# Graph attention layer on one core: four sign rows traded between ScalarE and VectorE, W loaded first, the last remainders on GpSimd, late row sums in f16, and the first sums begun before the last projection

## The chip, the cores and the metric

The kernel runs on one core of a Trainium2 chip. The metric is the device time of one execution in microseconds (us), as a median over runs. The core has TensorE (PE in the profile, its weight loads PEld), VectorE (DVE), ScalarE (ACT), GpSimd (POOL) and SyncE (SP, which here only issues loads and stores). Each engine works through its own list in order and waits on semaphores.

## The reference

x is 4096 x 128 in f32, adj 4096 x 4096 in int32 with about one entry in 500 set, W 128 x 128, a1 and a2 vectors of 128.

```
h   = maximum((x - mean(x)) / sqrt(var(x) + 1e-5), 0)
Wh  = h @ W;  s1 = Wh @ a1;  s2 = Wh @ a2
e   = leaky_relu(s1[:, None] + s2[None, :], 0.2)
att = softmax(where(adj > 0, e, -9e15), axis=1)
out = x + elu(att @ Wh)
```

## The kernel before, in words

The exponential of a leaky ReLU is one product of a factor of the row and a factor of the column where s1 + s2 is positive, and another such product where it is negative. So the softmax needs no 4096 x 4096 exponentials: it is two masked sums over the columns. The sums "A" (`sum_a`) take the neighbours of negative sign, the sums "B" (`sum_b`) the others. Wh times its factor is kept as two f16 parts, a high part (written by ScalarE, `high`, L935) and a remainder (L400 on GpSimd, L611 on VectorE for the last group), side by side in `Y`, so each sum is one matmul with 258 columns.

**Tiling.** The 4096 nodes are 8 groups of 4 slots of 128. As columns, a group's 4 slots pass through a pipeline once ("the head"): row statistics (L431, L436), transposition on TensorE (`turn_h`, `turn_x`), ReLU and copy on ScalarE (`store_hT`, L915), projection with W and with W a1, W a2 (`project`, L1111), reading of s1 and s2 (`read_s12`), the exponential factors on ScalarE (`factors`, L930), the products on VectorE (`scale_rows`, L487), the high part, the remainder, and the row sum (`sum_rows`, L1100). The row sum, weighted by the inverse factor, is the mean of Wh that a node without neighbours gets. As rows, each group then goes through 8 halves r of 16 slots ("the sums"): 4 tiles b of 128 nodes by 2 halves hf of the columns. A half is 32 matmuls of 258 columns. Group 0 takes its halves in another order, (0,0), (1,0), (0,1), (1,1), then (2,0) and so on; r = 4 is thus the first half of tile 2.

**Masks.** Per half VectorE turns the adjacency into 0/8 codes (`code_edges`, L452) and makes the two masks out of it and the signs of s1 + s2: `mask_b` (L460) and `mask_a` (L464). The signs come from ScalarE, one ACTIVATE per slot and group of rows (L920), 32 per group; four slots of each half of group 0 come from VectorE (`first_signs`, L500). The masks of halves 2 and 3 of group 0 are made in two parts: the quarter of slots 16 to 23 (`quarter_masks`) and, once all 32 signs are there, slots 24 to 31 (`masks_behind_quarter`, L527, L531).

**Ends of tiles.** When a tile's B sums are done, ScalarE scales them (`scale_sums`, L987), VectorE adds the A sums (`add_sums`, L638), and only then may TensorE start the tile that uses the same PSUM bank: `wait_for_half` waits for `sums_read`. Half r = 4 of group 0 waits so for tile 0.

**Order.** All order is written out by hand. Each engine's list: head for groups 0 to 7, group 0 of the sums, a branch on a flag (`choose_path`: whether the factors stay in range), a loop over groups 1 to 6, group 7. In the head ScalarE's signs of group 0 are spread over places given by three tables, `BEHIND_FACTORS`, `BEHIND_COPY` and `BEHIND_HIGH`. Before group 0 is over, ScalarE has in its list: `high(7)`, 3 signs, the row factors E (L975, L978), 10 signs of group 1, `scale_sums(0, 0)`, 2 signs, `scale_sums(0, 1)`, 12 signs, `scale_sums(0, 2)`, 8 signs. VectorE sums the rows of groups 6 and 7 itself (L779, L796, L799), and TensorE adds them over partitions (L1210).

**Loads.** SyncE loads x and the adjacency. ScalarE issues a1 and a2 (L902), then W (L903). The chip's first work on W is a square on ScalarE (L906), its sum on TensorE (`p_ssq`, L1070), the products W a1 and W a2 on VectorE (L543, L546), which wait also for a1 and a2 spread over the partitions by TensorE (L1067), and their spreading on ScalarE (`warep`, L910).

Of the kernel before, what the change touches and what calls it, by code (L numbers as in the profile page):

```python
# [6 lines left out]
def build(nc, x, adj, adjT, W, a1, a2, out):  # L7
# [6 lines left out]
    N, D = x.shape  # L14
# [46 lines left out]

    DVE_SIGNS = 4
    ACT_SIGNS = HS - DVE_SIGNS

# [5 lines left out]
    with ctx:  # L70
# [53 lines left out]
        invf = sb("invf", [P, G, B], f32)  # L124
        meanS = sb("meanS", [P, C], f32)
# [46 lines left out]
        PX = PT[:, 0, :]  # L172

# [45 lines left out]
        rows_step = sem("rows_step")  # L219
# [70 lines left out]

        def last_rows(k):

            return prod[:, (G - 2 + k) % RING, :, 0, 0:D]
# [64 lines left out]
        def _(pool):  # L358
# [36 lines left out]
            for g in range(G - 1):  # L395
# [6 lines left out]
                if g + AHEAD < G:  # L402
                    invert_std(g + AHEAD)

# [16 lines left out]
            with pool.Else():  # L421
                pool.wait_ge(y_ready, S - B)
                pool.wait_ge(rows_loaded, 16)
                pool.sem_inc(g_enter, 1)

        @block.vector
        def _(dve):
# [140 lines left out]
            for g in range(G):  # L568
# [195 lines left out]
            def group(w, last):  # L764

                for r in range(1, GH):
                    step(w, r, last)
                if not last:
                    step(w + 1, 0, False)

# [3 lines left out]

            dve.wait_ge(y_ready, S)
            for k in range(2):
                dve.wait_ge(prod_ready, G - 1 + k)
                dve.wait_ge(inv_ready, G - 1 + k)
# [3 lines left out]
            dve.wait_ge(mean_summed, G - 2)  # L782
# [12 lines left out]
            dve.wait_ge(rows_step, 2)  # L795
            dve.tensor_tensor(last_rows(0), last_rows(0), last_rows(1), ALU.add).then_inc(rows_step, 1)  # L796
            for k, n in enumerate((2, 1)):
                dve.wait_ge(rows_step, 3 + k)
                dve.tensor_tensor(last_rows(0)[:, 0:n, :], last_rows(0)[:, 0:n, :], last_rows(0)[:, n:2 * n, :],  # L799
# [502 lines left out]
```

## Time and profile before

| | us |
|---|---|
| runs, median of 3 (lowest to highest) | 277.24 (276.87 to 277.67) |
| profiled execution | 278.07 |
| its span | 276.4 |
| TensorE busy | 265.9 (96%) |
| VectorE busy | 246.1 (89%) |
| ScalarE busy | 192.5 (70%) |
| GpSimd busy | 43.5 (16%) |

The span is the time from the profile's first to its last record; the execution's own time is 1.67 us more. The granted TensorE clock is 0.993 of full speed over the span. The shares are means over two stages that differ: the head, to about 38 us, and the sums. Idle time of an engine that nobody waits for costs nothing, so the stretches and the waits say more than these shares.

### The profile page before, as it was taken

Reading aid. Unit: us, or ns where it says so; the run is one execution under the profiler, and the core shown is the slowest. Engines: PE = TensorE matmul, PEld = TensorE weight load, DVE = VectorE, ACT = ScalarE, POOL = GpSimd, SP = SyncE. Lnnn points to the kernel's source line nnn. Section 1 sums busy time; section 2 is a strip of 40 time slices with the busy share of each in tenths; the row PEclk is TensorE's granted clock in tenths of the full one; section 3 lists DMA queues with packets and bytes.
Section 4 is the critical chain, followed back from the end, with each engine's and each line's share of the span. In section 5 each row is a group of like instructions: output and inputs, shape, how many; then the busy total and the mean of one; then the engine's idle time right before and its main releaser. Section 6 shows DMA issues by size and latency. Waiting matters only on the chain.

```text
span 276.4 us, 6634 instructions
## 1 busy us (share of the span) xinstructions
PE 265.9 (96%) x2303; PEld 231.5 (84%) x2303; DVE 246.1 (89%) x501; ACT 192.5 (70%) x335; POOL 43.5 (16%) x68
## 2 busy tenths in 40 slices
PE   7999999899899999999999999999999999999991
PEld 5888988788788888888888888888888888888880
DVE  4799999999799999987999789978997899789983
ACT  2589997997999877787778777877787778001020
POOL 4389992110000100010001000100010000100000
PEclk9999999999999999999999999999999999999997
DMA  7999808089988897888788868898888878100100
GB/s 216 418 437 429 339 0 306 0 302 420 413 311 321 331 376 285 322 337 289 285 311 337 299 273 303 308 337 303 289 318 330 301 249 330 81 2 0 40 19 26
DMA packets 7527, 73.19 MB, mean 265 GB/s; under 512 B 903, under 2 KB 1557, under 8 KB 3029
## 3 DMA queue, kind: packets, MB, share of 16 engines
q1 hardware_dynamic: 6624, 69.47, 66.7%
q0 software_dynamic: 736, 3.42, 3.2%
q8 instruction: 10, 0.16, 0.2%
q10 hardware_dynamic: 148, 0.07, 0.1%
q14 instruction: 9, 0.07, 0.1%
HBM read 70.85 MB, written 2.11 MB: 264 GB/s over the span
## 4 chain that ended last, share of the span: by engine, by line
PE 81%; DVE 10%; issue 4%; DMA 2%; ACT 1%; DVEq 1%; ACTq 0%
PE PR L1131 18%; PE TP L1127 18%; PE PB L1131 18%; PE PA L1127 17%; DVE V L452 3%; DVE BT L460 2%; DMA BT<-in_W 2%; PE PB L1100 2%; PE TP L1091 2%; PE TP L1090 2%; PE PJ L1111 1%; PE PT L1111 1%; DVE V L464 1%; PE PA L1122 1%; PE PJ L1062 1%
## 5 line engine op out<-in xcount | busy, mean ns | idle before, releaser
L920 ACT ACTIVATE T_mem<-s1row,s (+1 forms) x248 | 156.2, 710 | 2.7 <-issue 2.3
L1127 PE MATMUL PA<-Y,V 128*128 128x258 f16 x512 | 115.4, 272 | 1.8 <-issue 1.0
L1131 PE MATMUL PB<-Y,BT 128*128 128x258 f16 x512 | 115.5, 273 | 0.0
L1127 PE MATMUL TP<-Y,V 128*128 128x258 f16 x512 | 113.7, 272 | 0.0
L1131 PE MATMUL PR<-Y,BT 128*128 128x258 f16 x512 | 113.6, 273 | 0.0
L452 DVE TENSOR_SCALAR V<-adj_sb 128x2048 uint8<-128x2048 int32 x64 | 78.8, 1231 | 12.9 <-PE PR L1131 8.8
L1127 PEld LDWEIGHTS PA<-Y,V 128*128 128x128 fp8e4 x512 | 50.1, 98 | 9.6 <-issue 2.3
L1127 PEld LDWEIGHTS TP<-Y,V 128*128 128x128 fp8e4 x512 | 50.1, 98 | 7.4 <-issue 0.2
L1131 PEld LDWEIGHTS PB<-Y,BT 128*128 128x128 fp8e4 x512 | 49.5, 97 | 7.5
L1131 PEld LDWEIGHTS PR<-Y,BT 128*128 128x128 fp8e4 x512 | 49.5, 97 | 7.5
L460 DVE TENSOR_TENSOR BT<-V,T_mem 128x512 int32<-128x512 int32 x62 | 42.8, 691 | 1.7 <-ACT T_mem L920 1.5
L464 DVE TENSOR_TENSOR V<-V,BT 128x512 int32<-128x512 int32 x62 | 43.2, 696 | 0.3
L418 POOL DMA_DIRECT2D out<-scratch x7 | 7.6, 1091 | 193.2 <-DVE scratch L672 193.2
L987 ACT ACTIVATE WhM<-PR,E 128x258 f32<-128x258 f32 x16 | 7.6, 472 | 24.1 <-PE PR L1131 24.0
L987 ACT ACTIVATE WhM<-PB,E 128x258 f32<-128x258 f32 x16 | 7.6, 473 | 22.4 <-PE PB L1131 22.4
L400 POOL TENSOR_TENSOR Y<-WhM,Y 128x258 f16<-128x258 f32 x28 | 21.6, 803 | 0.0
L996 ACT ACTIVATE scratch<-scratch 128x128 f32<-128x128 f32 x4 | 1.2, 310 | 15.2 <-DVE scratch L694 12.2
L374 POOL TENSOR_TENSOR rstd<-rstd,minushalf 128x4 f32<-128x4 f32 x8 | 10.1, 1268 | 0.6
L431 DVE BATCH_NORM_STATS2 stats<-x_sb 128x6 f32<-128x128 f32 x32 | 6.9, 277 | 3.6 <-DMA x_sb<-in_x 3.6
L935 ACT ACTIVATE Y<-WhM 128x1032 f16<-128x1032 f32 x8 | 8.5, 1068 | 1.7 <-DVE WhM L487 1.6
L1091 PE MATMUL TP<-negident,mv 128*128 128x128 f32 x48 | 9.3, 275 | 0.0
L1090 PE MATMUL TP<-ident,x_sb 128*128 128x128 f32 x48 | 9.3, 275 | 0.0
(131 smaller groups left out, 187.5 us busy)
## 6 DMA issues: line engine op xcount, KB each, us to landing
adj_sb<-in_adjT SPq DMA_DIRECT2D x30, 2048.0 KB, 7.8
adj_sb<-in_adjT SPq DMA_DIRECT2D x4, 1024.0 KB, 10.2
x_sb<-in_x SPq DMA_DIRECT2D x8, 256.0 KB, 4.8
out<-scratch POOLq DMA_DIRECT2D x7, 256.0 KB, 3.1
s1row<-s_rows POOLq DMA_DIRECT2D x1, 1536.0 KB, 10.7
out<-scratch SPq DMA_DIRECT2D x4, 64.0 KB, 2.2
BT<-in_W ACTq DMA_DIRECT2D x1, 64.0 KB, 4.5
BT<-in_a ACTq DMA_DIRECT2D x2, 0.5 KB
```

Source lines behind the costliest of these rows:

```text
L374: pool.tensor_tensor(rstd[:, slots(w)], rstd[:, slots(w)], minushalf[:, slots(w)], ALU.pow).then_inc(rstd_ready, 1)
L400: pool.tensor_tensor(Y[:, g * B + b, :, C:2 * C], prod[:, g % RING, b], Y[:, g * B + b, :, 0:C], ALU.subtract).then_inc(y_ready, 1)
L452: dve.tensor_scalar(V[:, r % R, :], adj_sb[:, b, hf * HC:(hf + 1) * HC], 0.0, float(EDGE), ALU.is_gt, ALU.mult).then_inc(v_ready, 1)
L460: dve.tensor_tensor(half_words(BT, r), half_words(V, r), signs, ALU.bitwise_and).then_inc(bt_ready, 1)
L464: dve.tensor_tensor(half_words(V, r), half_words(V, r), half_words(BT, r), ALU.bitwise_xor).then_inc(at_ready, 1)
L920: act.activation(T8[:, (w + 1) % 2, s, :], s1row[:, bass.ds(w * GC, GC)], ACT.Sign, bias=s12[:, s, 1:2]).then_inc(signs_ready, count)
L935: act.activation(y_half(g, 0), prod[:, g % RING], ACT.Copy).then_inc(high_ready, 1)
L987: act.activation(partB[:, b, :], PB[b % 2][:, 0:2 * C], ACT.Copy, scale=E[:, 1, bass.ds(w * B + b, 1)]).then_inc(partB_ready, 1)
L1090: nc.tensor.matmul(TP[:, b * P:(b + 1) * P], x_sb[:, s, :], ident[:, :], start=True, stop=False)
L1091: t = nc.tensor.matmul(TP[:, b * P:(b + 1) * P], mv[:, s, 0:1].to_broadcast([P, P]), negident[:, :], start=False, stop=True)
L1127: return nc.tensor.matmul(PA[b % 2][:, 0:2 * C], fp8_slot(V, r, s % HS), Y[:, s, 0, :], start=s == 0, stop=s == S - 1)
L1131: return nc.tensor.matmul(PB[b % 2][:, 0:2 * C], fp8_slot(BT, r, s % HS), Y[:, s, 1, :], start=s == 0 and not beside, stop=s == S - 1)
```

## The change

ScalarE issues W before a1 and a2. `warep` for a1 is spread after `store_hT(0)`, and `factors(0)` stands before `store_hT(1)`. TensorE turns h of group 0 slot by slot. All 32 signs of group 0's second half come from ScalarE but VectorE's four of the first half (seven signs behind `high(7)` where there were three); VectorE makes four signs of group 1 (slots 28 to 31), behind the masks of half (1,0), and ScalarE's first stretch of signs of group 1 is 8 and not 10. GpSimd makes the remainders of group 7 too. The row sums of groups 5, 6 and 7 are no longer f32 matmuls and VectorE additions: GpSimd splits the inverse factors into two f16 parts and TensorE sums `Y` against them, 12 matmuls of 258 columns behind half r = 4; VectorE copies the 2 x 258 result, and TensorE spreads it in 2 matmuls. 14 matmuls of half r = 0 stand ahead of `project(7)`. The transposes of s1 and of the extremes (L1201, L1202) go from behind the quarters to behind half r = 2. `step(1, 1)` of VectorE stands ahead of the branch.

```diff
+    LATE = 3
+    EARLY = 7
...
-            for g in range(G - 1):
+            for g in range(G):
                 pool.wait_ge(high_ready, g + 1)
...
+            late = invf[:, G - LATE:G, :].rearrange("p g b -> p (g b)")
+            pool.wait_ge(inv_ready, G)
+            pool.tensor_scalar(late, late, 2.0 ** 14, MAX_F16, ALU.mult, ALU.min).then_inc(pieces_step, 1)
+            pool.wait_ge(pieces_step, 1)
+            pool.tensor_copy(inv16[:, :, 0], late).then_inc(pieces_step, 1)
+            pool.wait_ge(pieces_step, 2)
+            pool.tensor_tensor(inv16[:, :, 1], late, inv16[:, :, 0], ALU.subtract).then_inc(pieces_step, 1)
...
             negate_s2(7)
+            masks_behind_quarter(2)
+            masks_behind_quarter(3)
...
-            first_signs(7, 2)
-            dve.wait_ge(high_ready, G)
-            dve.wait_ge(y_ready, S - B)
-            dve.tensor_tensor(y_half(G - 1, 1), prod[:, (G - 1) % RING], y_half(G - 1, 0),
-                              ALU.subtract).then_inc(y_ready, B)
-            dve.wait_ge(dve_signs, 2 * DVE_SIGNS)
-            masks_behind_quarter(2)
-            masks_behind_quarter(3)
...
-            dve.wait_ge(y_ready, S)
-            for k in range(2):
-                ...
-                dve.tensor_tensor(last_rows(k), last_rows(k), per_slot(invf[:, G - 2 + k, :], D), ALU.mult).then_inc(rows_step, 1)
             dve.wait_ge(e_ready, 1)
...
-            dve.tensor_tensor(last_rows(0), last_rows(0), last_rows(1), ALU.add).then_inc(rows_step, 1)
-            for k, n in enumerate((2, 1)):
...
             choose_path()
+            dve.wait_ge(late_summed, 1)
+            dve.tensor_copy(rowsum[:, :], p_late).then_inc(rowsum_ready, 1)
             code_edges(0, 7)
...
             masks(1, 0)
+            dve.wait_ge(wh_done, G)
+            dve.wait_ge(row_done, ROWS)
+            first_signs(7, 2, 1)
             code_edges(1, 1)
...
+            dve.wait_ge(dve_signs, 2 * DVE_SIGNS)
+            step(1, 1, False)
 
             dve.wait_ge(flag_ready, 1)
...
+            act.dma_start(W_sb[:, :], W[:, :]).then_inc(w_loaded, 16)
             for a, v in enumerate((a1, a2)):
                 act.dma_start(a_row[0:1, a * D:(a + 1) * D], v.unsqueeze(0)).then_inc(a_loaded, 16)
-            act.dma_start(W_sb[:, :], W[:, :]).then_inc(w_loaded, 16)
...
-            BEHIND_HIGH = {2: (2, 3), 3: (6, 7), 4: (10, 11), 5: (18, 19), 6: (22, 23), 7: (25, 28)}
+            BEHIND_HIGH = {2: (2, 3), 3: (6, 7), 4: (10, 11), 5: (18, 19), 6: (22, 23), 7: (25, 32)}
 
             store_hT(0)
+            spread_wa(0)
             normalise(1)
+            factors(0)
             store_hT(1)
-            factors(0)
...
-            signs(1, 0, 10)
+            signs(1, 0, 8)
             act.wait_ge(e_ready, 1)
             scale_sums(0, 0, True)
-            signs(1, 10, 12)
+            signs(1, 8, 10)
             scale_sums(0, 1, True)
-            signs(1, 12, 24)
+            signs(1, 10, 24)
             scale_sums(0, RT, True)
-            signs(1, 24, S)
+            some_signs(24, S - DVE_SIGNS, 1)
...
-            keep_busy(PJ[:, 0, :], 4)
+            keep_busy(PJ[:, 0, :], 5)
             pe.wait_ge(a_loaded, 32)
             nc.tensor.matmul(PR[:, 0:2 * D], ones[0:1, :], a_row, start=True, stop=True).then_inc(a_spread, 1)
-            keep_busy(PJ[:, 0, :], 3)
...
+            def sum_late_rows():
+                pe.wait_ge(pieces_step, 3)
+                pe.wait_ge(y_ready, S)
+                for k in range(LATE * B):
+                    t = nc.tensor.matmul(p_late, inv16[:, k, :], Y[:, S - LATE * B + k, 0, :], start=k == 0,
+                                         stop=k == LATE * B - 1)
+                t.then_inc(late_summed, 1)
...
-            SUMMED = {3: (0,), 4: (1,), 5: (2,), 6: (3, 4), 7: (5,)}
+            SUMMED = {3: (0,), 4: (1,), 5: (2,), 6: (3, 4)}
...
+                if w == G - 1:
+                    wait_for_half(0, 0)
+                    for s in range(EARLY):
+                        sum_a(0, 0, s)
+                        sum_b(0, 0, s, True)
                 project(w)
...
                         nc.tensor.matmul(PX[:, 0:2], ones[0:2, :], mmD[:, :], start=True, stop=True).then_inc(mm_spread, 1)
+                        sum_late_rows()
                     if first and r == R + 2:
-                        nc.tensor.matmul(PX[:, 0:D], ones[:, :], last_rows(0)[:, 0, :], start=True,
-                                         stop=True).then_inc(last_mean_summed, 1)
+                        for k in range(2):
+                            t = nc.tensor.matmul(PX[:, 0:D], ones[0:2, :], rowsum[:, k * C:k * C + D], start=k == 0,
+                                                 stop=k == 1)
```

## Rows read from the trace of the kernel before

**Rows 1.** Stretch in mid-loop: busy us of PE, PEld, DVE, ACT, POOL; clock, DMA share, GB/s.

```profile
100.00:150.00 50.00, 50.00 (x449) 43.52 (x448) 45.94 (x78) 38.53 (x65) 1.93 (x2) 1.00 0.85 318
```

**Rows 2.** TensorE's waits, 36 to 277 us: waiter, releaser, total, times, longest.

```profile
PE PA L1127 <- issue: 1.0, 1, 1.0
PE PA L1127 <- DVE V L464: 0.8, 1, 0.8
PE PJ L1111 <- ACT T_mem L915: 0.5, 1, 0.5
```

**Rows 3.** TensorE in order of time, 36 to 74 us: start, us, instruction, idle before.

```profile
37.31 1.16 PE L1111 MATMUL PJ<-Wext,T_mem 128*128 128x130 f32 x8 [0.50 <-ACT T_mem L915]
...
54.03 0.27 PE L1127 MATMUL PA<-Y,V 128*128 128x258 f16 x1 [1.03 <-issue]
...
65.24 0.38 PE L1210 MATMUL PT<-WhM,ones 128*128 128x128 f32 x2
...
73.57 0.27 PE L1127 MATMUL PA<-Y,V 128*128 128x258 f16 x1 [0.80 <-DVE V L464]
```

**Rows 4.** ScalarE in order of time, 42 to 53 us.

```profile
42.90 1.08 ACT L935 ACTIVATE Y<-WhM 128x1032 f16<-128x1032 f32 x1 [1.61 <-DVE WhM L487]
43.88 1.93 ACT L920 ACTIVATE T_mem<-s1row,s 128x512 int8<-128x512 f32 x3
...
46.42 6.22 ACT L920 ACTIVATE T_mem<-s1row,s 128x512 int8<-128x512 f32 x10
52.55 0.46 ACT L987 ACTIVATE WhM<-PB,E 128x258 f32<-128x258 f32 x1
```

**Rows 5.** VectorE in order of time, 47 to 71 us.

```profile
47.86 0.42 DVE L527 TENSOR_TENSOR BT<-V,T_mem 128x256 int32<-128x256 int32 x1
...
52.04 1.29 DVE L779 TENSOR_TENSOR WhM<-WhM,invf 128x512 f32<-128x512 f32 x2
...
53.45 0.48 DVE L638 SCALAR_TENSOR_TENSOR WhM<-PA,E,WhM 128x258 f32<-128x258 f32 x1
...
70.99 0.69 DVE L460 TENSOR_TENSOR BT<-V,T_mem 128x512 int32<-128x512 int32 x1 [1.53 <-ACT T_mem L920]
```

**Rows 6.** GpSimd in order of time: its last remainders, and an early inverse root.

```profile
5.12 1.04 POOL L374 TENSOR_TENSOR rstd<-rstd,minushalf 128x4 f32<-128x4 f32 x1
...
33.66 9.77 POOL L400 TENSOR_TENSOR Y<-WhM,Y 128x258 f16<-128x258 f32 x12
```

**Rows 7.** The chain of waits, its first 13 us: start, us, what.

```profile
0.87 0.53 ACTq L902
...
1.69 4.52 DMA BT<-in_W
...
6.59 0.79 PE PB L1070 x2
7.39 0.85 PE PJ L1062 x4
8.24 0.85 PE TP L1081 x4
...
12.01 0.61 ACT T_mem L915
```

**Rows 8.** ScalarE in order of time, 8 to 12 us.

```profile
8.17 0.69 ACT L910 ACTIVATE warep<-ones,Wext 128x128 f32<-128x128 f32 x2 [1.63 <-DVE Wext L546]
9.13 0.60 ACT L915 ACTIVATE T_mem<-TP 128x512 f32<-128x512 f32 x1 [0.27 <-PE TP L1081]
9.62 1.64 ACT L941 ACTIVATE scratch<-x_sb,offset,rstd 128x128 f32<-128x128 f32 x4
```

**Rows 9.** VectorE in order of time, 6 to 8 us, and TensorE's first spreading.

```profile
3.53 1.22 PE L1067 MATMUL PR<-BT,ones 1*128 1x256 f32 x2
...
6.23 0.48 DVE L543 TENSOR_TENSOR BT<-BT,PR 128x128 f32<-128x128 f32 x2 [0.45 <-DMA BT<-in_W]
6.64 1.11 DVE L441 TENSOR_SCALAR scratch<-x_sb,mv,rstd 128x128 f32<-128x128 f32 x4
```

More of the change, by code:

```diff
@@ L764, in group @@
             def group(w, last):
-                for r in range(1, GH):
+                for r in range(2, GH):
                     step(w, r, last)
@@ L1132, in sum_b @@
                                         start=s == 0 and not beside, stop=s == S - 1)
-            turn_h(0)
-            keep_busy(PJ[:, 0, :], 2)
-            pe.wait_ge(hT_ready, 1)
-            pe.wait_ge(warep_ready, 1)
-            nc.tensor.matmul(p_s2, warep[:, 1, :], columns(0, SHIFT_COLS), start=True, stop=True).then_inc(s2_spread, 1)
-            project(0)
-            turn_h(1)
-            pe.wait_ge(scale_step, 3)
-            zero = ident[:, :].bitcast(mybir.dt.bfloat16)[0:1, 4:5]
-            nc.tensor.matmul(PB0[:, :], zero.to_broadcast([1, P]), zero.to_broadcast([1, 512]), start=True, stop=False)
-            project(1)
-            pe.wait_ge(negident_step, 2)
-            SUMMED = {3: (0,), 4: (1,), 5: (2,), 6: (3, 4), 7: (5,)}
-            for w in range(ROWS, G):
-                turn_x(w)
-                if w == ROWS:
-                    spread_s1(0)
-                for g in SUMMED.get(w, ()):
-                    sum_rows(g)
-                project(w)
-                if w == ROWS + 2:
-                    spread_s1(1)
             def wait_for_half(w, r):
@@ L1173, in wait_for_half @@
                 pe.sem_inc(half_started, 1)
+            turn_h(0)
+            keep_busy(PJ[:, 0, :], 2)
+            pe.wait_ge(hT_ready, 1)
+            pe.wait_ge(warep_ready, 1)
+            nc.tensor.matmul(p_s2, warep[:, 1, :], columns(0, SHIFT_COLS), start=True, stop=True).then_inc(s2_spread, 1)
+            project(0)
+            turn_h(1)
+            pe.wait_ge(scale_step, 3)
+            zero = ident[:, :].bitcast(mybir.dt.bfloat16)[0:1, 4:5]
+            nc.tensor.matmul(PB0[:, :], zero.to_broadcast([1, P]), zero.to_broadcast([1, 512]), start=True, stop=False)
+            project(1)
+            pe.wait_ge(negident_step, 2)
+            SUMMED = {3: (0,), 4: (1,), 5: (2,), 6: (3, 4)}
+            for w in range(ROWS, G):
+                turn_x(w)
+                if w == ROWS:
+                    spread_s1(0)
+                for g in SUMMED.get(w, ()):
+                    sum_rows(g)
+                if w == G - 1:
[3 more added lines that the diff above has]
+                        sum_b(0, 0, s, True)
+                project(w)
+                if w == ROWS + 2:
+                    spread_s1(1)
             def group(w, first, last):
@@ L1177, in group @@
                     b, hf = part(w, r)
-                    for j in range(HS // 2 if first and r in (2, 3) else 0, HS):
+                    begun = (EARLY, 0, HS // 2, HS // 2)[r] if first and r < R else 0
+                    for j in range(begun, HS):
                         s = hf * HS + j
@@ L1196, in group @@
                                 sum_b(rr, rr - 2, s)
+                    if first and r == 2:
                         pe.wait_ge(prod_ready, G - 1)
```

45 lines of the change are left out of this document (23 added, 22 removed).

## The prediction, on record before the changed kernel was run

> **What bounds the kernel now.** I read the stretches first. From 100 to 150 us TensorE is busy in all 50.00 us with 449 matmuls, so one matmul of 258 columns takes 50 / 449 = 0.111 us of issue time, a half of 32 takes 3.56, and VectorE (45.94) and ScalarE (38.53) have room [rows 1]. Then TensorE's waits behind 36 us: there are three in the whole rest of the run, of 1.0, 0.8 and 0.5 us [rows 2]. So after 38 us the time is the number of matmuls plus these waits, and all that can change the total is when the sums start, what is added to TensorE's list, and how the waits grow or go. The sizes in time order: `project(7)` starts at 37.31 after 0.50 of idle for the copy of h; half r = 4 of group 0 starts at 54.03; half (1,1) at 73.57 [rows 3]. Idle is counted from a modelled end, 0.27 behind the last issue, where the next issue was due at 0.11, so the last two cost 1.03 + 0.16 = 1.19 and 0.80 + 0.16 = 0.96 us of issue time.
>
> Who ends the wait of r = 4? It needs tile 0's sums read. ScalarE reaches `scale_sums(0, 0)` at 52.55, right behind a closed run of 10 signs, and ends it at 53.01 [rows 4]; VectorE, busy with L779 to about 53.3, then adds at 53.45 to 53.93 [rows 5]. Both were late by about the same. ScalarE is idle for 1.61 us only ahead of `high(7)`, which waits for VectorE's last product at 42.87, and works without a gap from 42.90 on [rows 4]. The place to look at is thus ScalarE's list from 42.90 on, since the change adds to it.
>
> **Part 1, the head.** Call X what the head gains. All times below are of the old trace, to be shifted by X. W is issued at 1.69 and lands 4.52 later, and what follows it is on the chain: 0.79 of sum of squares, 0.85 of filler, 0.85 of transposes [rows 7]. As first on the queue it is issued at 0.87, so by the same 4.52 it lands at 5.39, 0.82 sooner; transposes end at 9.09 - 0.82 = 8.27. VectorE's side: the normalisation (1.11) starts at 6.64 and can start at 6.16 at the earliest, when GpSimd's inverse root ends (5.12 + 1.04) [rows 6, 9]; that is 0.44 to 0.48 sooner, `warep` for a2 follows at 8.17 - 0.44 = 7.73, and ScalarE is free at 8.1. So `store_hT(0)` starts at 8.30 and not 9.13. Then comes the `warep` of a1, about 0.30 (the second of the two in 0.69) [rows 8], so group 1's normalisation starts at 8.30 + 0.49 + 0.30 = 9.09 and not 9.62, ends 0.53 sooner, and the next transposes and `store_hT(1)` (12.01 before) come some 0.6 sooner. `factors(0)`, now in front of it, takes about 0.5 while TensorE transposes. TensorE runs from there without a gap into the head's last group. X = 0.6. Bounds: the load may land sooner than its 4.52 since fewer loads are ahead of it, and VectorE's first product, freed from `store_hT(1)`, comes up to 1.4 sooner; if all of this went through, X would be 1.4. Below: if a1 and a2, now behind W, land with it at 5.4, L1067 (1.22) ends at 6.6 and L543 starts 0.4 later than now [rows 9]; X is then between -0.3 and 0.1.
>
> The Trainium skill ("DMA: Bandwidth & Descriptors", section on queues, rings and completion order) has the descriptors of one ring consumed in ring order, each of the 16 engines having one ring for ScalarE's loads. By that rule the two little rows stand behind W's packets and may land only with it, which is the first rival below; the old trace shows them landing at 3.5 from in front of W and can't show the other order.
>
> **Part 2, TensorE before r = 2.** `sum_rows(5)` goes (8 instructions of 0.111 = 0.89) and 14 sum matmuls (1.56) fill that and the 0.50 to 0.66 of wait before `project(7)`, which stays where it is, at 37.3. The sums are then 1.56 us ahead: r = 2's second part, reached before after 96 + 2 instructions behind 38.31, at 49.2, is reached at 47.8 (the quarter masks at 44.2 cost 0.3 of the lead, and the two transposes have moved). It needs masks made of all 32 signs. ScalarE's sign spacing is 6.13 / 10 = 0.613 [rows 4]. Seven signs behind 43.88 end at 48.2. VectorE waits for them, makes two operations of 0.42 [rows 5], and r = 2 starts at 49.2, where it started before. **The lead of 1.56 is lost there**, because four signs (2.45 us) went to the engine that is last. VectorE's freed time (L611, four signs) buys nothing: it stands in wait for ScalarE.
>
> GpSimd's share: group 7's remainders are 4 x 0.81 (9.77 / 12) [rows 6] from 44.0, so 47.2, and the three little f16 operations after it end by 48.2. Hidden by the same wait for the signs; r = 2 would see them only from 1.23 each on, and the f16 parts are needed at 58.9. Lower bound 3 us for the four, upper, with VectorE's masks in between, 5 (ready at 49.0): no cost either way.
>
> **Part 3, r = 4.** ScalarE: 48.2, E takes 46.42 - 45.72 = 0.70 as before, then 8 signs (4.9) to 53.8, where it was at 52.55: two signs more in all, 1.2 later. `scale_sums` 53.8 to 54.25, then VectorE's mean (0.2; it is no longer held by L779, so the 0.24 lost there is saved) and its add of 0.48, TensorE at 55.1 instead of 54.03: **+1.05**. TensorE gets there at 53.0, since r = 2 and r = 3 started as before, and waits 2.1.
>
> **Part 4, work added to TensorE.** 12 matmuls behind r = 4: 12 x 0.111 = **+1.34** (two-column weights; no such shape in the trace; lower bound, were they bound by weight loads alone, 0.5; upper 12 x 0.22 = 2.7 as an f32 pair; I take the spacing of the same 258 moving columns). L1210, one f32 matmul in 2 instructions, becomes 2 in 4: **+0.22** [rows 3]. Both stand on the path, since TensorE has no wait left from here. VectorE loses L779's 1.29 and the additions and gains a copy of 2 x 258 (between 0.3 and 0.5); the copy waits for the 12 matmuls at 60.3, and VectorE comes to it at 62.2: no cost.
>
> **Part 5, (1,1).** VectorE waited till 70.99 for mask (1,1), 1.53 after its last work [rows 5]; that is the branch and ScalarE's late signs. Now the step stands ahead of the branch. Behind add_sums(0, 2) at 65.1, which ScalarE's 14 signs (from 55.7, 8.6 us, plus 0.46) allow at 64.8, VectorE has code and masks of (1,0) 3.0, signs 1.7, code 1.2, mean 0.25, mask, code and mask 2.6: 73.9. TensorE needs it at 75.0 (r = 4 at 55.1, + 4 halves of 3.57 + 3.57 of (1,0) + 1.34 + 0.67 of small matmuls). The wait of 0.96 goes: **-0.96**. The branch (1.5) then stands ahead of mask (1,2), which ends at 77.7, TensorE coming at 78.6. The cover is 0.9.
>
> **Sum.** +1.05 + 1.34 + 0.22 - 0.96 = +1.65 behind the head, -0.6 in the head: +1.05 us. The profiled execution would be 278.07 + 1.05 = 279.1 us, its span 277.5. That execution is 0.83 above the median of the runs, so the median is 277.24 + 1.05 = 278.3 us.
>
> **Rivals.** *(a) a1 and a2 come with W.* The head gains nothing, X near -0.1: +1.75, 279.0 us. For it: they are now behind 128 rows of the same queue. Against: they are 1 KB, and their landing took 2 to 2.7 us.
>
> *(b) The head gives more.* X of 1.4 carried through: +0.25, 277.5 us. For it: VectorE's and ScalarE's first steps gain that much. Against: TensorE's own list in the head loses nothing before `sum_rows(5)`, and its one wait before the sums is of 0.50 [rows 3], so it can't take 0.8 more out of its waits.
>
> *(c) VectorE is the bound, and is relieved: faster.* VectorE's list before half (1,1) has hardly a hole, its masks are what every half waits for, and it loses over 3 us of work (L779 alone has 1.29 [rows 5]). The place is the masks behind the quarter and `scale_sums(0, 0)`. If ScalarE's 32nd sign came by 46.9 (I have 48.2), TensorE would keep its lead: -1.56 - 1.19 - 0.96 + 1.34 + 0.22 = -2.15, with X -2.75: 274.5 us. Each part of the lead kept counts. It decides from 1.3 us that ScalarE must be earlier against TensorE than the old rows have it. Against it: nothing in ScalarE's list ahead of `high(7)` is taken away, and `high(7)` waits for VectorE's product, whose list ahead of it is unchanged.
>
> *(d) GpSimd is late.* If the exclusive use of memory by VectorE's masks stretched the remainders to over 1.3 us each, r = 2 would start later still: 279.5 us. Against: the rows have 0.81, with masks beside them.
>
> **How the numbers follow.** The forecast, with X from 0.3 to 1.0, has 0.45; (a) 0.15, (b) 0.20, (c) 0.15, (d) 0.05. Under 0.3% (0.83 us) this kernel can't be told from no change; that is 276.4 to 278.1. Slower: (a), (d) and two thirds of the forecast, 0.50. Same: a third of the forecast and three quarters of (b), 0.30. Faster: (c) and a quarter of (b), 0.20. The range 276.6 to 279.3 holds all of the forecast, (a) and most of (b), and leaves out (d) and the greater part of (c). Within the forecast alone it is 277.9 to 278.6.
>
> **What would show it.** In the new trace, with the first `store_hT(1)` as the measure of X (12.01 before): the first sum matmul at 35.8 - X; ScalarE's seventh sign behind `high(7)` ending 5.3 us after that `high` starts, and VectorE idle until then, just ahead of the masks that were L527; a TensorE wait of about 1.2 ahead of r = 2's second part and one of about 2 ahead of r = 4, released in the end by ScalarE's scaling; 12 matmuls in 1.34; no wait at (1,1). I am wrong if ScalarE is not the last at r = 2 and r = 4, or if X is over 1.5.

## The result, and the profile after

The changed kernel takes 280.25 us (median of 8 runs, 280.07 to 281.06), the kernel before 277.46 in the same series (8 runs, 276.87 to 279.38): a ratio of 1.0105, 95% interval 1.0087 to 1.0124, so slower by 2.8 us. Run again in a later series it took 280.66 against 276.99 (1.0133, 1.0117 to 1.0148). The direction was forecast; the size was 1.05 us, and 280.25 lies beyond the range's end of 279.3. The profiled execution takes 280.26 us, its span is 278.6.

From the page, the kernel after (busy us, share of the span, instructions of each engine):

```profile
PE 266.1 (96%) x2305; PEld 231.0 (83%) x2305; DVE 245.3 (88%) x496; ACT 192.6 (69%) x335; POOL 48.8 (18%) x75
```

The same stretch as [rows 1], after (busy us of PE, PEld, DVE, ACT, POOL; clock, DMA share, GB/s):

```profile
100.00:150.00 50.00, 50.00 (x449) 43.52 (x448) 44.71 (x76) 38.37 (x65) 1.20 (x1) 1.00 0.83 305
```

Mid-loop it is the same kernel: 449 matmuls in 50.00 us. All that changed lies before it. TensorE's waits behind 36 us, after (waiter, releaser: total, times, longest):

```profile
PE PA L1146 <- issue: 1.9, 1, 1.9
PE PA L1146 <- DVE V L546: 1.3, 1, 1.3
PE PA L1146 <- DVE s1row L612: 0.4, 1, 0.4
PE PA L1146 <- DVE V L537: 0.2, 1, 0.2
```

The wait at (1,1) and the one before `project(7)` of [rows 2] are gone, the wait ahead of r = 4 is longer, and one of 1.3 stands ahead of r = 2, as forecast. TensorE in order of time, after (start, us, instruction, idle before):

```profile
4.57 1.22 PE L1078 MATMUL PR<-BT,ones 1*128 1x256 f32 x2 [0.60 <-DMA BT<-in_a]
...
6.30 1.06 PE L1073 MATMUL PJ<-ones 128*128 128x128 f32 x4
...
49.87 0.27 PE L1146 MATMUL PA<-Y,V 128*128 128x258 f16 x1 [1.33 <-DVE V L546]
...
55.70 0.27 PE L1146 MATMUL PA<-Y,V 128*128 128x258 f16 x1 [1.88 <-issue]
...
59.67 1.48 PE L1119 MATMUL PJ<-Y,inv 128*2 128x258 f16 x12
61.08 0.28 PE L1146 MATMUL PA<-Y,V 128*128 128x258 f16 x1
...
271.05 1.92 PE L1146 MATMUL TP<-Y,V 128*128 128x258 f16 x16
```

The first matmul of half r = 5 before:

```profile
58.00 0.28 PE L1127 MATMUL PA<-Y,V 128*128 128x258 f16 x1
```

ScalarE, after:

```profile
3.97 0.31 ACT L911 ACTIVATE BT<-BT 128x128 f32<-128x128 f32 x1 [0.54 <-DMA BT<-in_W]
...
11.45 0.57 ACT L923 ACTIVATE T_mem<-TP 128x512 f32<-128x512 f32 x1
...
43.45 1.08 ACT L945 ACTIVATE Y<-WhM 128x1032 f16<-128x1032 f32 x1 [1.61 <-DVE WhM L502]
44.43 4.38 ACT L928 ACTIVATE T_mem<-s1row,s 128x512 int8<-128x512 f32 x7
...
49.42 5.00 ACT L928 ACTIVATE T_mem<-s1row,s 128x512 int8<-128x512 f32 x8
54.33 0.45 ACT L998 ACTIVATE WhM<-PB,E 128x258 f32<-128x258 f32 x1
```

VectorE, after:

```profile
14.13 1.21 DVE L502 TENSOR_TENSOR WhM<-PJ,WhM 128x1024 f32<-128x1024 f32 x1
...
16.91 0.17 DVE L488 TENSOR_TENSOR s<-PT,rstd 128x8 f32<-128x8 f32 x1
...
18.05 0.52 DVE L498 TENSOR_TENSOR fr<-WhM,rstd 128x8 f32<-128x8 f32 x1
...
19.83 1.67 DVE L467 TENSOR_SCALAR V<-adj_sb 128x2048 uint8<-128x2048 int32 x1
...
28.32 2.93 DVE L515 TENSOR_SCALAR T_mem<-s1row,stats 128x512 int8<-128x512 f32 x4
...
42.19 1.23 DVE L502 TENSOR_TENSOR WhM<-PJ,fr 128x1024 f32<-128x1024 f32 x1
...
48.84 0.42 DVE L542 TENSOR_TENSOR BT<-V,T_mem 128x256 int32<-128x256 int32 x1 [2.42 <-ACT T_mem L928]
...
55.12 0.48 DVE L647 SCALAR_TENSOR_TENSOR WhM<-PA,E,WhM 128x258 f32<-128x258 f32 x1
```

The useful zero for reading the two traces side by side is the end of VectorE's last product, which releases `high(7)`: 42.87 before [rows 4], 42.19 + 1.23 = 43.42 after. Behind it:

- r = 2's second part starts at 49.87, that is 6.45 later; seven signs take 4.38 and VectorE has stood 2.42 us for them.
- r = 4 starts 55.70 - 43.42 = 12.28 later, before 54.03 - 42.87 = 11.16: **+1.12**. Who ends it is read as before: `scale_sums(0, 0)` at 54.33 right behind a closed run of 8 signs, VectorE's add at 55.12, the matmul at 55.70.
- The 12 late matmuls take 1.48. From r = 4 to r = 5 it is 5.38 (61.08 - 55.70) against 3.97 (58.00 - 54.03): **+1.41**.
- The small f32 matmuls (L1239) cost **+0.42**: 0.64 for four instructions, against 0.22 for two [rows 3].
- The wait at (1,1) is gone: **-0.96**.

That is +1.99 behind the product. The product itself comes 0.55 later, not 0.6 sooner. Together +2.54; the last group of matmuls (L1146, 271.05; 268.47 in the trace of before) is +2.58. (The span is only +2.2, since the last store landed some 0.4 sooner.) So the list behind the product behaves as the prediction had it, and the head does not. The experiments ask why, and check the other terms one by one.

### The profile page after: what moved, and what is told of

Its sections match the earlier page's. It is cut to its first block, busy times and chain, and to the rows that moved or that the text cites. A ratio compares the mean times of both kernels' runs of the same rounds, so it can differ in the third digit from the quotient of the medians.

```text
span 278.6 us, 6637 instructions
## 1 busy us (share of the span) xinstructions
PE 266.1 (96%) x2305; PEld 231.0 (83%) x2305; DVE 245.3 (88%) x496; ACT 192.6 (69%) x335; POOL 48.8 (18%) x75
## 4 chain that ended last, share of the span: by engine, by line
PE 83%; ACT 6%; DVE 5%; issue 3%; DMA 1%; ACTq 0%; DVEq 0%
PE PA L1146 20%; PE PB L1150 20%; PE PR L1150 20%; PE TP L1146 20%; ACT T_mem L928 3%; ACT Y L945 1%; DMA BT<-in_a 1%; DVE T_mem L515 1%; ACT WhM L940 1%; DVE fr L498 1%; DVE V L467 1%; PE PT L1130 1%; PE PJ L1073 1%; ACT T_mem L923 1%; PE PJ L1119 1%
## 5 line engine op out<-in xcount | busy, mean ns | idle before, releaser
L1146 PE MATMUL PA<-Y,V 128*128 128x258 f16 x512 | 115.4, 272 | 3.8 <-issue 1.9
L1146 PE MATMUL TP<-Y,V 128*128 128x258 f16 x512 | 113.7, 272 | 0.0
L1146 PEld LDWEIGHTS PA<-Y,V 128*128 128x128 fp8e4 x512 | 50.1, 98 | 12.2 <-issue 4.5
L1146 PEld LDWEIGHTS TP<-Y,V 128*128 128x128 fp8e4 x512 | 50.1, 98 | 7.4
L406 POOL TENSOR_TENSOR Y<-WhM,Y 128x258 f16<-128x258 f32 x32 | 26.2, 849 | 0.6 <-ACT Y L945 0.6
L380 POOL TENSOR_TENSOR rstd<-rstd,minushalf 128x4 f32<-128x4 f32 x8 | 8.9, 1113 | 0.6
```

Of the source, the lines that this page charges most:

```text
L380: pool.tensor_tensor(rstd[:, slots(w)], rstd[:, slots(w)], minushalf[:, slots(w)], ALU.pow).then_inc(rstd_ready, 1)
L406: pool.tensor_tensor(Y[:, g * B + b, :, C:2 * C], prod[:, g % RING, b], Y[:, g * B + b, :, 0:C], ALU.subtract).then_inc(y_ready, 1)
L1146: return nc.tensor.matmul(PA[b % 2][:, 0:2 * C], fp8_slot(V, r, s % HS), Y[:, s, 0, :], start=s == 0, stop=s == S - 1)
```

## The experiments

Each series was timed beside the kernel before: its medians were 277.05 (first), 277.24 (second), 277.05 (third), 276.99 (fourth). Every experiment has its ratio to before of its own series; the edits are against the changed kernel unless said. In each series all ran in turn on one chip, in the second on another chip than in the other three. The changed kernel itself is known at two values, 280.25 (ratio 1.0105) and 280.66 (1.0133), so a gain against it is known to some 0.4 us.

**Theory A** (the prediction's, continued): ScalarE's list behind `high(7)` and the added matmuls are the loss. **Rival B**: the loss is in the head, before the sums. Both turn out to hold a part. (In the expectations "Theory 1", "Theory 2" and "Theory 3" name what the single run tests.)

### First series: one part back at a time

**Signs back.** Group 0's slots 28 to 31 are VectorE's again, group 1's ScalarE's.

```diff
+            first_signs(7, 2)
+            dve.wait_ge(dve_signs, 2 * DVE_SIGNS)
             masks_behind_quarter(2)
...
-            first_signs(7, 2, 1)
...
-            BEHIND_HIGH = {..., 7: (25, 32)}
+            BEHIND_HIGH = {..., 7: (25, 28)}
...
-            signs(1, 0, 8)
+            signs(1, 0, 10)
```

> The changed kernel with the trade of signs undone: VectorE makes group 0's signs 28 to 31 again (behind the quarter masks), ScalarE has 3 signs behind high(7), 10 of group 1 ahead of the first scaling, and all 32 of group 1. Theory 1 (ScalarE is last at halves r = 2 and r = 4): its list up to scale_sums(0, 0) is two signs shorter, so r = 4 starts at 54.5 where the changed kernel has 55.70, and the kernel is 1.2 us faster than the changed one, about 279.1. Rival (the loss is GpSimd's remainders of group 7 or the 12 late matmuls, and the signs only fill waits): r = 4 moves by less than 0.3 and the time stays at 280.2.

Measured 279.45 us, ratio 1.0083 (1.007 to 1.0097). In its trace r = 4 starts 11.06 behind the last product (12.28 after, 11.16 before): the expected 1.2 is there. The timed gain is 0.8 against 280.25 and 1.2 against 280.66. r = 2 does not come sooner, since VectorE's four signs (from 47.55) took 2.29 us there, and not the 1.66 that they took in the kernel before with GpSimd idle: GpSimd's last remainders (45.71 to 48.77) now run beside them.

**Head back.** a1 and a2 ahead of W, fillers 4 + 3, `store_hT(1)` ahead of `factors(0)`, all transposes behind one wait.

```diff
-            act.dma_start(W_sb[:, :], W[:, :])
             for a, v in enumerate((a1, a2)):
                 act.dma_start(a_row[...], v.unsqueeze(0))
+            act.dma_start(W_sb[:, :], W[:, :])
...
-            factors(0)
             store_hT(1)
+            factors(0)
```

> The changed kernel with the head as before: W behind a1 and a2, the fillers of TensorE, the spread of W a1, factors(0) behind store_hT(1), h of group 0 turned when all four slots are there. Theory 1 (the head's lead of 0.56 at store_hT(1) turns into a loss of 0.55 by the product of group 7, because VectorE and GpSimd meet at other places): the product of group 7 ends at 42.9 and not 43.4, and the kernel is about 0.5 faster than the changed one, 279.7. Rival (the head's edits gain their 0.56 and something else, such as the early sums or the later groups' row sums, delays VectorE): the product of group 7 comes later still, at 43.9 to 44.0, and the time is 280.8.

Measured 279.39 us, 1.0082 (1.0069 to 1.0095). VectorE's last product starts at 41.18: sooner than after (42.19), and sooner than in the first trace of before (41.64). The new head is slower than the old one, by about a microsecond.

**The kernel before with the new head** (the same edits the other way round, on before).

> The kernel before with the head's edits alone (W first, fillers, spread of W a1 behind store_hT(0), factors(0) ahead of store_hT(1), h turned slot by slot). Theory 1: slower than before by about 0.5, 278.0, with VectorE's signs of group 3 or its code of half 1 stretched beside GpSimd's remainders. Rival: faster by 0.5 to 0.6, 276.9.

Measured 278.58 us, 1.005 (1.0038 to 1.0062): +1.5 us from the head alone, where the prediction had -0.6. Last product at 42.59. This is the run that turns the question from A to B for the part not forecast. Its expected 278.0 was half a microsecond too low.

**Scaling early.** VectorE makes both groups' four signs, and ScalarE's two scalings stand behind 5 and 8 signs.

```diff
-            signs(1, 0, 8)
+            signs(1, 0, 5)
             scale_sums(0, 0, True)
-            signs(1, 8, 10)
+            signs(1, 5, 8)
             scale_sums(0, 1, True)
```

> The changed kernel with VectorE making group 0's signs 28 to 31 as well as group 1's, and ScalarE scaling tile 0's sums behind 5 signs of group 1 and tile 1's behind 8, where the changed kernel has 8 and 10. Theory 1: r = 2's second part at 49.1, r = 4 at 52.9 and not 55.70, as TensorE then has no wait of more than 0.3 there: 2.8 faster than the changed kernel, 277.4, level with the kernel before. Rival (VectorE becomes the last with eight signs): r = 4 at 54.5 or later, 279 or more, with waits of TensorE for masks at r = 5 to (1,1).

Measured 278.37 us, 1.0048 (1.0035 to 1.0061). The wait ahead of r = 4 fell to 0.2; r = 4 starts at 54.02, 10.5 behind the last product. The expected 52.9 and 277.4 us were missed: the wait ahead of r = 2 stayed at 1.3, now for VectorE's own signs (2.29, beside GpSimd's remainders).

### Where the head's loss is

The kernel before, run again unchanged, is the reference here (its own time 277.21, span 275.6).

> The kernel before once more, for a second profile. In its first profile W was used at 6.23 us, 4.5 us after its issue; in the run head_back, with the same order of loads, at 4.38. Theory 2 (the late W of the first profile was a slow draw, and the 0.82 us that loading W first was to gain isn't there in the common execution): W is used by 4.5 and VectorE's second product starts at 14.5 to 14.7 instead of 15.06, the time being 277.0 to 277.4. Rival (W lands late in this kernel as a rule): W is used at 6.0 or later, second product at 15.0.

Its rows (ScalarE, VectorE, GpSimd, TensorE in turn; "the power" below is GpSimd's L374, L380 in the changed kernel):

```profile
4.58 0.31 ACT L906 ACTIVATE BT<-BT 128x128 f32<-128x128 f32 x1 [1.17 <-DMA BT<-in_W]
11.61 0.60 ACT L915 ACTIVATE T_mem<-TP 128x512 f32<-128x512 f32 x1 [0.75 <-PE TP L1081]
...
5.86 0.45 DVE L543 TENSOR_TENSOR BT<-BT,PR 128x128 f32<-128x128 f32 x2
14.66 1.22 DVE L487 TENSOR_TENSOR WhM<-PJ,WhM 128x1024 f32<-128x1024 f32 x1
17.26 0.15 DVE L473 TENSOR_TENSOR s<-PT,rstd 128x8 f32<-128x8 f32 x1
18.39 0.13 DVE L483 TENSOR_TENSOR fr<-WhM,rstd 128x8 f32<-128x8 f32 x1
19.78 1.20 DVE L452 TENSOR_SCALAR V<-adj_sb 128x2048 uint8<-128x2048 int32 x1
28.23 2.09 DVE L500 TENSOR_SCALAR T_mem<-s1row,stats 128x512 int8<-128x512 f32 x4
41.24 1.22 DVE L487 TENSOR_TENSOR WhM<-PJ,fr 128x1024 f32<-128x1024 f32 x1
44.73 1.66 DVE L500 TENSOR_SCALAR T_mem<-s1row,stats 128x512 int8<-128x512 f32 x4
...
15.60 3.49 POOL L400 TENSOR_TENSOR Y<-WhM,Y 128x258 f16<-128x258 f32 x4
19.32 1.70 POOL L374 TENSOR_TENSOR rstd<-rstd,minushalf 128x4 f32<-128x4 f32 x1
20.30 3.06 POOL L400 TENSOR_TENSOR Y<-WhM,Y 128x258 f16<-128x258 f32 x4
...
268.06 1.92 PE L1127 MATMUL TP<-Y,V 128*128 128x258 f16 x16
```

Two things are seen. First, **W's landing is a draw**. W is used at 4.58 here; in the first trace of before the load took 4.52 [rows 7] and W was used at 6.23. That cost the whole execution 0.4 us (second product 15.06, here 14.66; last matmuls 268.47, here 268.06), so the first trace of before was no measure of what loading W first can gain. Against 4.58, the changed kernel's 3.97 gains nothing: VectorE comes to its first work on W (L543) at 5.86 here and at 5.89 after, from its own statistics, whatever landed before. For the same reason the late landing of a1 and a2 costs nothing there (TensorE's spreading starts at 4.57, where it was 3.53 [rows 9]). In a later trace of this order of loads (the combined version with the old head, below) W was used at 5.68, and the second product still came at 14.67. `store_hT(1)` comes at 11.45 against 11.61.

Second, **the stretch between VectorE's second product and its last is not rigid**. It is 41.24 - 14.66 = 26.58 here, 26.58 in the first trace of before, and 42.19 - 14.13 = 28.06 after. The second product came 0.53 sooner and the last 0.95 later: 1.48 us appeared in between, in code that the change did not touch. (The changed kernel's second trace, further down, has 14.38 and 42.42, a stretch of 28.04.) GpSimd, after:

```profile
15.06 3.48 POOL L406 TENSOR_TENSOR Y<-WhM,Y 128x258 f16<-128x258 f32 x4
...
18.78 1.01 POOL L380 TENSOR_TENSOR rstd<-rstd,minushalf 128x4 f32<-128x4 f32 x1
19.75 3.49 POOL L406 TENSOR_TENSOR Y<-WhM,Y 128x258 f16<-128x258 f32 x4
...
44.60 2.87 POOL L406 TENSOR_TENSOR Y<-WhM,Y 128x258 f16<-128x258 f32 x4 [0.63 <-ACT Y L945]
```

Follow both engines. In before, GpSimd starts a group's remainders at 15.60, 1.66 ahead of VectorE's reading of the next projection (17.26). After, it is 15.06 and 16.91: 1.85 ahead, since that reading waits for a projection on TensorE that came only 0.27 sooner (15.72 for 15.99). That 0.19 decides who comes first a little later. Before, VectorE's code (L452) starts at 19.78 beside GpSimd's power, which takes 1.70 while the code takes its usual 1.20. After, the power is done in 1.01, the next remainder starts at 19.75, 0.08 ahead of the code at 19.83, and now the code takes 1.67. `fr` took 0.52, not 0.13, just before, and the four signs of group 3 take 2.93, not 2.09. (Those four signs are not undisturbed before either: with GpSimd idle they take 1.66, at 44.73 above.) The balance against before: 0.19 + 0.39 + 0.47 + 0.84 lost, some 0.4 won back in waits between code and signs.

The Trainium skill ("SBUF — State Buffer", section "Who interferes with whom") says that VectorE in its two-port modes and GpSimd hold a shared pair of ports in turn, for the whole of an instruction, so that whoever starts first keeps the other waiting. These rows agree for code and remainder: before, the code starts 0.52 ahead of the remainder (20.30) and takes its 1.20; after, the remainder starts 0.08 ahead and the code takes 0.47 more. For the power they do not: it starts 0.46 ahead of the code, and yet is the one that ends late, by 0.69, at 21.02 just behind the code's end at 20.98. So the order of the starts in the rows does not say by itself who is kept waiting.

**Theory 1**: the loss is the late landing of a1 and a2. **Theory 2**: it is this phase between GpSimd and VectorE, set by `factors(0)` moved ahead of `store_hT(1)`.

**`factors(0)` alone back.**

```diff
             normalise(1)
-            factors(0)
             store_hT(1)
+            factors(0)
             factors(1)
```

> The changed kernel with factors(0) behind store_hT(1) again and nothing else of the head undone. Theory 1 (it was factors(0) that let VectorE's first product, and with it GpSimd, run ahead of TensorE, so that they meet at other places): GpSimd's first remainder leads VectorE's reading of group 2 by 1.66 us and not 1.85, code of half 1 takes 1.20, the signs of group 3 take 2.08, the stretch from second to last product 26.6 and the time about 278.8. Rival (loading W first or the fillers of TensorE made the difference): stretch 28.05, time 280.

Measured 278.87 us, 1.0075 (1.0061 to 1.0089). Its VectorE and GpSimd rows:

```profile
14.51 1.22 DVE L502 TENSOR_TENSOR WhM<-PJ,WhM 128x1024 f32<-128x1024 f32 x1
...
19.62 1.20 DVE L467 TENSOR_SCALAR V<-adj_sb 128x2048 uint8<-128x2048 int32 x1
...
28.07 2.09 DVE L515 TENSOR_SCALAR T_mem<-s1row,stats 128x512 int8<-128x512 f32 x4
...
41.09 1.23 DVE L502 TENSOR_TENSOR WhM<-PJ,fr 128x1024 f32<-128x1024 f32 x1
...
19.16 1.70 POOL L380 TENSOR_TENSOR rstd<-rstd,minushalf 128x4 f32<-128x4 f32 x1
```

The second product is 0.38 later than after and the last 1.10 sooner; the stretch is 26.58 again, and the time falls by 1.4 (against 280.25) to 1.8 (against 280.66). a1 and a2 still land behind W here. Of the two theories above, the second holds and the first falls for this part. What is left, 278.87 - 277.05 = +1.8, is what the prediction had behind the head, +1.65.

**The phase by another hand.** `factors(0)` stays in front; GpSimd is held back by two small fills of unused columns.

```diff
+            for i in range(2):
+                pool.memset(scratch[:, 2 * GC + 256 + i * 128:2 * GC + 384 + i * 128], 0.0)
             for g in range(G):
```

> The changed kernel with two memsets of 128x128 on GpSimd ahead of the first remainder, some 0.3 us of idle work and nothing else. From VectorE's second product to its last (group 1 to group 7) the kernels without the head's edits take 26.6 us and those with them 28.05. Theory 1 (GpSimd, 0.19 us further ahead of VectorE's reading of s1, s2 of group 2 than before, now meets VectorE's code of half 1 and its signs of group 3, which then take 1.67 and 2.9 us and not 1.20 and 2.08): with GpSimd held back the stretch is 26.6 to 26.8 again, and the kernel is 1.4 us faster than the changed one, about 278.6, although work was only added. Rival (the stretch is longer because of the order of ScalarE's or TensorE's work in the head): the stretch stays at 28.0 and the time at 280.0.

Measured 279.72 us, 1.0083 (1.0066 to 1.0099). VectorE and TensorE rows:

```profile
9.88 1.94 PE L1132 MATMUL PT<-Wext,T_mem 128*128 128x130 f32 x8
...
20.58 1.20 DVE L469 TENSOR_SCALAR V<-adj_sb 128x2048 uint8<-128x2048 int32 x1
...
28.98 2.08 DVE L517 TENSOR_SCALAR T_mem<-s1row,stats 128x512 int8<-128x512 f32 x4
```

With 0.34 us on GpSimd the code takes 1.20 and the signs 2.08 again, and the stretch is 26.87: in the trace the mechanism is confirmed by a different edit. In the time it is confirmed only in part: the total is 0.5 below 280.25 (0.9 below 280.66) where 278.6 was expected (its fastest run, 278.8, comes near). The profile shows a second draw: the first projection took 1.94, where after shows it at 1.06, and the second product came at 15.13.

```profile
9.76 1.06 PE L1130 MATMUL PT<-Wext,T_mem 128*128 128x130 f32 x8
```

The same eight instructions take 1.8 times as long, near the ratio of TensorE's two levels (2.4 and 1.2 GHz). The granted clock reads 1.00 in this stretch of both traces, so that it is the clock is read from the durations alone. The traces of this study have this projection between 1.05 and 1.94: where in the head TensorE becomes faster differs from execution to execution. Whether it is this draw that ate the rest of the gain is argued from one profile, not shown.

### The added matmuls

**The 12 late matmuls moved into the wait**: behind r = 3 and not r = 4.

```diff
+                    if first and r == R - 1:
+                        sum_late_rows()
                     if first and r == R:
...
-                        sum_late_rows()
```

> The changed kernel with the 12 late matmuls behind half r = 3 and not behind r = 4, so that they lie in TensorE's wait of 1.88 us ahead of r = 4. Theory 1 (they cost their own 1.34 us only because they stand where TensorE has no wait): r = 4 starts as before, r = 5 comes 1.34 sooner, 1.3 us faster than the changed kernel, about 278.7. Rival (TensorE's wait only moves on to r = 5 or r = 6, masks being late): under 0.4 faster.

Measured 278.89 us, 1.0063 (1.0044 to 1.0083). r = 4 in its trace:

```profile
55.85 0.27 PE L1146 MATMUL PA<-Y,V 128*128 128x258 f16 x1 [0.47 <-issue]
```

The wait of 1.88 is now 0.47, r = 4 starts where it did (12.28 behind the product), and r = 5 follows 3.98 later (59.83) and not 5.38: 1.40 us is gone, and 1.4 (against 280.25) to 1.8 (against 280.66) in the time. So TensorE's added work is dear only where TensorE has no wait; ScalarE's lateness sets r = 4 by itself.

**The 12 matmuls done twice** (the second pass starts its sums anew, so the result is the same).

```diff
+                for _ in range(2):
-                for k in range(LATE * B):
+                    for k in range(LATE * B):
```

> The changed kernel with the 12 late matmuls made twice, in their place behind r = 4 (the first result is overwritten). Theory 1: 12 more at 0.111, 1.34 us slower than the changed kernel, 281.3. Rival (weight loads of two columns or the small output make them cheaper or dearer than the spacing of 0.111, or a later wait absorbs them): slower by under 0.7 or over 2.

Measured 281.54 us, 1.0155 (1.0138 to 1.0172).

```profile
59.92 2.80 PE L1120 MATMUL PJ<-Y,inv 128*2 128x258 f16 x24
```

24 take 2.80, 12 take 1.48: 1.32 for twelve, 0.110 each, and +1.3 in the time. A matmul with two-column weights costs what a full one of 258 moving columns costs (0.111 in mid-loop).

### All together

**Combined**: GpSimd's two fills, the late matmuls behind r = 3, slots 28 and 29 on ScalarE and 30 and 31 on VectorE, scaling behind 3 and 5 signs of the next group.

```diff
+            first_signs(7, 2, 0, 2)
+            dve.wait_ge(dve_signs, DVE_SIGNS + 2)
             masks_behind_quarter(2)
...
-            BEHIND_HIGH = {..., 7: (25, 32)}
+            BEHIND_HIGH = {..., 7: (25, 30)}
...
-            signs(1, 0, 8)
+            signs(1, 0, 3)
             scale_sums(0, 0, True)
-            signs(1, 8, 10)
+            signs(1, 3, 5)
             scale_sums(0, 1, True)
```

> The changed kernel with GpSimd held back as in the run pool_delay, the 12 late matmuls behind r = 3, and the signs of group 0's slots 28 to 31 shared: two from ScalarE, two from VectorE; ScalarE scales tile 0's sums behind 3 signs of group 1 and tile 1's behind 5. Theory 1: 1.4 from the first; r = 2's second part 1.3 sooner; r = 4 and r = 5 together 3.3 sooner than in the changed kernel at the same phase: 275.2 to 275.8, faster than the kernel before. Rival (VectorE becomes the last from r = 4 on): waits of TensorE for masks between r = 4 and (1,1), 277 or more.

Measured 276.53 us (12 runs), 0.9978 (0.9964 to 0.9991): the first of these that is not slower than before. The expected 275.2 to 275.8 was missed; in its trace the stretch is 26.87, as with the fills alone, and TensorE has two waits left, of 0.5 and 0.2, so the rival (VectorE last from r = 4 on, 277 or more) did not come either.

**Combined, with `factors(0)` back and without the fills.**

> The run combined with factors(0) behind store_hT(1) in place of the two memsets on GpSimd. Theory 1: stretch 26.6 and not 26.87, second product up to 0.1 later, 0.2 faster than combined: 276.3, faster than the kernel before by 0.8. Rival (the phase isn't restored): stretch 28.05, 277.8.

Measured **276.3 us** (11 runs, 276.1 to 276.86), 0.9973 (0.9965 to 0.9982), the fastest of all, if by no more than the spread of its neighbours: 0.75 us below before and about 4 below the change. Its waits behind 36 us:

```profile
PE PA L1148 <- DVE V L546: 0.5, 1, 0.5
PE PA L1148 <- DVE V L537: 0.2, 1, 0.2
```

Against the changed kernel's four waits of 3.8 us in all (0.4 + 0.2 + 1.3 + 1.9), 0.7 is left; its stretch between the products is 26.60.

**Combined, with the whole old head.**

> The run combined with the whole head as in the kernel before and without the memsets: W behind a1 and a2, factors(0) behind store_hT(1), the old fillers. Theory 2 (the new head gains nothing in the common execution): within 0.3 of the run combined_factors_back, 276.3. Rival (W first gains its 0.6 to 0.8): 276.9 or more.

Measured 276.54 us, 0.9983 (0.9973 to 0.9994). It is 0.24 us above the last, and the two intervals overlap: all of W's and the transposes' moves together are worth about a quarter of a microsecond, if anything.

### What was still open: is it the clock in the head?

The changed kernel again, as the measure for the next.

> The changed kernel once more, as the partner of the next run and for a second profile. Theories 1 and 2: stretch 28.05, r = 4 12.3 us behind the end of the last product, 1.0105 of the kernel before, 280.0.

Measured 280.66 us, 1.0133 (1.0117 to 1.0148); stretch 28.04, wait ahead of r = 4 1.87, as in its first trace.

**Eight fillers and not five** ahead of the wait for a1 and a2, so that TensorE does not idle there.

```diff
-            keep_busy(PJ[:, 0, :], 5)
+            keep_busy(PJ[:, 0, :], 8)
```

> The changed kernel with 8 fillers on TensorE ahead of the wait for a1 and a2 and not 5, so that the 0.6 us of idle there is filled. Theory 3 (TensorE's clock rises late because its list has a hole at 4 us): the clock rises by 9.9 us and the median is 0.4 to 0.8 below after_again. Rival (the moment of the rise is the draw of the execution): the median within 0.3 of after_again, with the same spread between runs.

Measured 280.24 us, 1.0114 (1.0099 to 1.013), 0.4 below the unchanged one of this series.

```profile
6.22 0.61 PE L1073 MATMUL PJ<-ones 128*128 128x128 f32 x4
```

The four fillers that take 1.06 in the changed kernel (its row at 6.30) take 0.61: by these durations TensorE is at its faster level by 6.2. The gain is about 0.4 us, and the intervals overlap, so it is not told from none.

**The fastest version with eight fillers.**

> The run combined_factors_back (0.9973 of the kernel before) with 8 fillers ahead of the wait for a1 and a2. Theory 3: 0.3 to 0.6 faster than that one, ratio 0.9955. Rival (chance): ratio within 0.001 of 0.9973.

Measured 276.49 us, 0.9983 (0.9974 to 0.9992), no better than 276.3, where 0.3 to 0.6 less was expected. The clock in the head is no explanation of the missed 1.5 us; the first traces of before and after also have the first projection alike, at 1.06.

## Why the prediction was right in direction and wrong in size

The direction does not rest on the step that failed: the parts behind the head alone make the kernel slower.

**Part 1, the head, is the step that failed.** It took X = 0.6 "to be shifted by X" through all later times. By its own measure, the first `store_hT(1)`, X was even there: 12.01 to 11.45, 0.56 (0.16 against the second trace of before, 11.61). At VectorE's second product the gain was in fact there: 14.13 (14.38 in the changed kernel's second trace) against 14.66 of the second trace of before (and 15.06 of the first, whose W landed late). But the shift did not pass on. GpSimd moved by 0.54, VectorE's next reading by 0.35, the order of code and remainder at 19.8 us flipped, and the stretch to the last product grew from 26.58 to 28.06. X at the last product is -0.95 against the common execution of before, -0.55 against the first trace; the lower bound given was -0.3. The `factors(0)` move, priced as harmless "while TensorE transposes", is the edit that does it: undone alone it gives back 1.4 to 1.8 us. The prediction saw that this move frees VectorE's first product by up to 1.4, but counted it only as a possible gain. A second fault of the same step is that its gain of 0.82 from W was read off one load of 4.52 us, which was a slow draw; with the other draws VectorE is not there to use W before 5.86.

**Rival (a)** had a1 and a2 landing with W. They were used at 4.57, 0.60 behind W (3.97), where they were used at 3.53 ahead of it. The Trainium skill ("DMA: Bandwidth & Descriptors", section on queues, rings and completion order) has the descriptors of one ring consumed in ring order; the trace agrees, as far as the order of use shows. But VectorE came to L543 only at 5.89, so the price of (a), +0.7 on the forecast, is not where the loss came from. **Rival (d)** named the right mechanism, VectorE and GpSimd keeping each other waiting, at the wrong place: group 7's remainders take 2.87 / 4 = 0.72 each and delay nothing in the changed kernel, while VectorE's work of groups 2 and 3 was stretched. Where VectorE makes signs beside those remainders they do cost it 0.6 us (2.29 for 1.66, in the runs with the signs back and with scaling early).

**Part 2 held.** The lead of the sums was lost at r = 2 as said: seventh sign 5.36 behind the start of `high(7)` (5.3 forecast), VectorE idle for it, wait 1.33 (about 1.2). Small misses: the first sum matmul came at 36.35 after a wait of 0.42 for the copied row, which no step had (it comes of the stretched head: with `factors(0)` back that matmul stands at 35.26 without a wait), and the masks of the quarter cost 0.2 and not 0.3. Neither reached the end.

**Part 3 held**: +1.12 for +1.05, wait 1.88 for 2, ScalarE last.

**Part 4**: the 12 matmuls are +1.41 for +1.34 (the lower bound of 0.5 given beside it rests on no row; twelve more took 1.32). L1210's follower is the mis-sized term: +0.42 for +0.22. Its four instructions with 2 x 128 weights cost 0.64, where twice the old pair would be 0.44.

**Part 5 held**: -0.96, no wait at (1,1).

Behind the head the sum is +1.99 for +1.65, a miss of 0.34; the head's is 1.15 to 1.55. **Rival (b)** (a head that gives more) and **rival (c)** (VectorE relieved, faster) did not come about: ScalarE was never earlier against TensorE, as "against it" had said. The combined version shows where (c) was half right: with two signs on each engine and the scaling brought forward, the waits do go, but the kernel ends only 0.75 us below before. That the added matmuls eat the rest is a reckoning from their 1.3 us and 0.42, not a run.

Still open: what sets the moment at which TensorE becomes faster in the head, which varied between executions of like kernels; why undoing the signs showed 1.2 us in the trace and 0.8 to 1.2 in the times; why holding GpSimd back gave the trace its stretch back and the time only a part; and how often W lands late behind a1 and a2 (used at 4.38, 4.58, 5.68 and 6.23 in the four traces of that order, at 3.96 to 4.16 in all thirteen with W first).

## What to carry to other kernels

A time saved on one engine is not a shift of the whole list: where two engines stretch each other, follow both through the next few groups and ask whose instruction now starts first. Before a gain is priced from the landing of one load, look at a second execution of the same kernel, and at when the engine that uses it gets there at all. Added matmuls are best put where TensorE already waits (1.4 us here), and a closed run of work ahead of a scaling that a later half needs should be no longer than that half's masks can bear.

## What the runs showed of the hardware that was not expected

- A change of 0.19 us in the lead of GpSimd over VectorE, at 17 us, costs 1.48 us by 42 us; in all kernels of this study with `factors(0)` in front and no fills the stretch is 28.04 to 28.07, in all with it behind 26.58 to 26.60, so it is the order of the list and not chance.
- Four f32 to int8 comparisons of 128x512 on VectorE take 1.66 us with GpSimd idle (before, at 44.73), and 2.08 to 2.93 beside GpSimd's power and remainders (2.09 at 28.23 before, 2.93 at 28.32 after).
- GpSimd's power of 128x4, 1.01 us otherwise, takes 1.70 when VectorE's code starts 0.46 behind it: the earlier start did not keep it from being the one stretched.
- A 64 KB load issued at about 1.7 us was used at 4.58 in one execution and at 6.23 in another of the same kernel; issued first on its queue it was used at 3.96 to 4.16 in thirteen traces.
- A matmul with weights of 2 columns and 258 moving columns of f16 takes 0.110 us, as one with 128 columns of weights does.
